# Causal attention: key tiles two at a time in one column section, and row maxima by two reductions with the sign put on by ScalarE's copy

**Profiler page.** How to read it: one execution, slowest core, us unless ns; L and a number is a source line. 1 busy time by engine, 2 the same in 40 slices (tenths; PEclk the granted TensorE clock), 3 DMA queues, 4 the chain that set the end, 5 groups by cost and what they waited for, 6 DMA issues and landing times.

```text
span 1741.7 us, 24932 instructions
## 1 busy us (share of the span) xinstructions
PE 1583.3 (91%) x8674; PEld 934.4 (54%) x8674; DVE 1152.0 (66%) x2496; ACT 773.3 (44%) x1611; POOL 872.7 (50%) x724
## 2 busy tenths in 40 slices
PE   4899999995899999999899999999999999899876
PEld 3787777774445444444444444444444444433655
DVE  7566666642886777777767777777777777700566
ACT  4323222321015565565555555655555556567211
POOL 0000000002016677677766767767667768767541
PEclk8999999998557999999999999999999999989988
DMA  5455665456930044115205403503504500131898
GB/s 181 133 177 168 193 194 186 142 168 166 221 84 20 19 91 122 32 48 125 73 20 113 113 19 80 144 14 82 140 14 92 127 28 19 53 107 31 258 333 290
DMA packets 109979, 201.37 MB, mean 116 GB/s; under 512 B 14368, under 2 KB 32288, under 8 KB 108832
## 3 DMA queue, kind: packets, MB, share of 16 engines
q1 hardware_dynamic: 98768, 177.79, 37.3%
q10 hardware_dynamic: 11088, 22.02, 3.8%
HBM read 123.22 MB, written 76.28 MB: 115 GB/s over the span
## 4 chain that ended last, share of the span: by engine, by line
PE 70%; DVE 14%; DMA 5%; issue 4%; ACT 2%; POOL 2%; SPq 1%; ACTq 0%; POOLq 0%; DVEq 0%
PE psO L1280 15%; PE psS L1257 15%; PE psM L1232 12%; PE psP L1174 10%; PE psL L1286 6%; PE psP L1187 5%; DMA gr<-gate 3%; DVE psM L1024 3%; PE psP L1198 3%; DVE mx L1027 3%; DVE mmax L1040 2%; PE psT L1129 2%; PE psL L1295 2%; POOL acc L718 2%; ACT Pb L837 1%
## 5 line engine op out<-in xcount | busy, mean ns | idle before, releaser
L837 ACT ACTIVATE Pb<-psS 128x512 f32<-128x512 f32 (+3 forms) x1101 | 504.9, 531 | 399.2 <-PE psS L1257 382.5
L718 POOL TENSOR_TENSOR acc<-acc,Pb 128x1024 f32<-128x1024 f32 (+2 forms) x308 | 597.4, 1970 | 131.9 <-PE psO L1280 101.2
L1027 DVE TENSOR_REDUCE mx<-psM 128x1 f32<-128x512 f32 x722 | 458.5, 683 | 181.7 <-PE psM L1232 181.6
L1232 PE MATMUL psM<-Ks,Qs 96*128 96x512 f32 (+3 forms) x1218 | 441.7, 398 | 71.1 <-DVE mx L1027 26.4
L1257 PE MATMUL psS<-Qs,Ks 97*128 97x512 f32 (+1 forms) x1223 | 474.8, 408 | 12.4 <-ACT Pb L837 6.6
L1257 PEld LDWEIGHTS psS<-Qs,Ks 97*128 97x128 f32 x1223 | 231.8, 195 | 286.7 <-issue 128.0
L1232 PEld LDWEIGHTS psM<-Ks,Qs 96*128 96x128 f32 x1218 | 235.0, 199 | 141.0 <-DVE mx L1027 55.5
L1024 DVE CUSTOM_DVE_ANT_0 psM<-psM,negm 128x128 f32<-128x128 f32 (+3 forms) x496 | 234.4, 524 | 102.0 <-PE psM L1232 101.5
L1280 PE MATMUL psO<-Pb,Vs 128*32 128x512 f32 (+3 forms) x2304 | 278.4, 555 | 6.1 <-POOL Pb L701 6.1
L701 POOL TENSOR_SCALAR_AFFINE_SELECT Pb<-Pb 128x256 f32<-128x256 f32 x240 | 94.7, 407 | 172.5 <-ACT Pb L837 170.4
L665 POOL TENSOR_TENSOR rstd<-ve,mhalf 128x4 f32<-128x4 f32 x16 | 16.1, 1009 | 322.5 <-DVE ve L926 322.5
(11 more groups left out here) (109 smaller groups left out, 1784.1 us busy)
## 6 DMA issues: line engine op xcount, KB each, us to landing
Qs<-q_hi SPq DMA_DIRECT2D x32, 512.0 KB, 12.9
Ks<-k_hi SPq DMA_DIRECT2D x32, 512.0 KB, 10.9
xt<-in_L_attn_x SPq DMA_DIRECT2D x8, 1024.0 KB, 6.1
q_hi<-st_hi SPq DMA_DIRECT2D x32, 256.0 KB, 3.1
q_lo<-st_lo SPq DMA_DIRECT2D x32, 256.0 KB, 3.1
k_hi<-st_hi SPq DMA_DIRECT2D x32, 256.0 KB, 4.0
k_lo<-st_lo SPq DMA_DIRECT2D x32, 256.0 KB, 4.3
v_quad<-vs SPq DMA_DIRECT2D x32, 256.0 KB, 3.3
```

Source lines behind the costliest of these rows:

```text
L718: g.tensor_tensor(to[:, :, o:], to[:, :, o:], Pb[s % RING][:, heads, o:], ALU.add).then_inc(sum_done, 1)
L837: a.activation(weights(s, h)[:, o:], score_bank(s * HQ + h, last)[:, o:], ACT.Exp, scale=SCALE).then_inc(exp_done, 1)
L1027: ins = v.tensor_reduce(flat[:, heads, slots], bank[:, 0:ns * w].rearrange("p (a b c) -> p a b c", a=nh, c=w), AX.X, ALU.max)
L1232: ins = t.matmul(bank[:, z * w:(z + 1) * w], Q[0:STACK, h, tile * P:(tile + 1) * P], K[0:STACK, h, k0:k0 + w], start=(z == 0), stop=(z == ...
```

**Old kernel.**

| what | value |
|---|---|
| median of three runs | 1740.84 us |
| the profiled execution's own time | 1743.55 us |
| its span | 1741.7 us |
| PE busy | 1583.3 us (91%) |
| DVE busy | 1152.0 us (66%) |
| ACT busy | 773.3 us (44%) |
| POOL busy | 872.7 us (50%) |
| chain that ended last | PE 70%, DVE 14%, DMA 5%, issue 4%, ACT 2%, POOL 2% |
| granted TensorE clock, 600 to 1000 us | 0.97 |

**Task.**

```python
B, T, D, H = 2, 2048, 512, 16            # Dh = 32
xn = layernorm(x)
q, k, v = (xn @ W).reshape(B, T, H, Dh)  # for W in Wq, Wk, Wv
scores = einsum('bthd,bshd->bhts', q, k)
mask = tril(ones((T, T)))
scores = scores * mask                   # masked scores are 0, not -inf
attn = softmax(scores / T ** 0.5)
out = einsum('bhts,bshd->bthd', attn, v).reshape(B, T, D)
g = silu(layernorm(xn, gamma, beta) @ ternary(weight).T + bias)
result = x + (out @ Wo) * g
```

**Patch.** The order on TensorE becomes: scores of s+1, scores of s+2, values of s, values of s+1. The maxima's share of a step goes with the scores of the step one ahead instead of two. mx gets six slots for a tile instead of four. The fifth holds 0, but -1e30 for the last row of the sequence; the sixth holds 0; two reductions, over five and over six slots, take the place of a reduction, a max and two negations. ScalarE's copy becomes a multiplication by -1.

```diff
+MXC = CT + 2
-                banks.append(([(h, i, f * CW, CW)], slice(h, h + 1), slice(i * CT + f, i * CT + f + 1)))
+                banks.append(([(h, i, f * CW, CW)], slice(h, h + 1), slice(i * MXC + f, i * MXC + f + 1)))
...
-            g.memset(zrow[:], 0.0).then_inc(const_c, 1)
-            pool.wait_ge(const_c, 4)
-            g.affine_select(out=zrow[:], in_=zrow[:], compare_op=ALU.is_gt, fill=-BIG, base=P - 1,
-                            pattern=[[0, HQ], [0, NT]], channel_multiplier=-1).then_inc(const_c, 1)
-            pool.wait_ge(const_c, 5)
-            g.memset(zrow[:, :, 0:NT - 1], 0.0).then_inc(const_c, 1)
+            masks_none = mx[:].rearrange("p (h t) c -> p h t c", h=HQ)[:, :, NT - 1, CT]
+            g.affine_select(out=masks_none, in_=masks_none, compare_op=ALU.is_gt, fill=-BIG, base=P - 1,
+                            pattern=[[0, HQ]], channel_multiplier=-1).then_inc(const_c, 1)
...
-                        a.copy(mrow[half][i][:], all_banks[max_bank(n)][0:HQ * HALF, 0:P]).then_inc(mrow_done, 1)
+                        a.mul(mrow[half][i][:], all_banks[max_bank(n)][0:HQ * HALF, 0:P], -1.0).then_inc(mrow_done, 1)
...
-                    if s >= 2:
-                        max_rows(max_share(qn, s - 2, h))
+                    if s >= 1:
+                        max_rows(max_share(qn, s - 1, h))
...
-                v.tensor_reduce(mred[:, cols].rearrange("p (h t) -> p h t", h=HQ),
-                                mx[:].rearrange("p (h t) c -> p h t c", h=HQ)[:, :, tiles, :], AX.X, ALU.max).then_inc(mred_done, 1)
-                dve.wait_ge(mred_done, 2 * e + 1)
-                v.tensor_tensor(mmax[:, cols].rearrange("p (h t) -> p h t", h=HQ), mred[:, cols].rearrange("p (h t) -> p h t", h=HQ),
-                                zrow[:, :, tiles], ALU.max).then_inc(mred_done, 1)
-                dve.wait_ge(mred_done, 2 * e + 2)
-
-                v.tensor_scalar(mneg[:, at:at + HQ * HALF], mmax[:, cols], -1.0, None, ALU.mult).then_inc(mneg_done, 1)
-                v.tensor_scalar(mneg[:, at + HQ * HALF:at + 2 * HQ * HALF], mmax[:, cols], 0.0, -1.0, ALU.max, ALU.mult).then_inc(mneg_done, 1)
+                slots = mx[:].rearrange("p (h t) c -> p h t c", h=HQ)[:, :, tiles, :]
+                for i in range(2):
+                    top = mtop[:, at + i * HQ * HALF:at + (i + 1) * HQ * HALF].rearrange("p (h t) -> p h t", h=HQ)
+                    v.tensor_reduce(top, slots[:, :, :, 0:CT + 1 + i], AX.X, ALU.max).then_inc(mtop_done, 1)
...
-                run(1, (qn, par), None)
-                for s, (c, j) in enumerate(STEPS):
-                    if s + 2 < NSTEP:
-                        run(s + 2, (qn, par), s)
-                    elif s + 2 > NSTEP and more:
-                        run(0, (qn + 1, 1 - par), s)
+                def ahead(s, slots):
+                    if s < NSTEP:
+                        run(s, (qn, par), slots)
+                    elif more:
+                        run(s - NSTEP, (qn + 1, 1 - par), slots)
                     else:
-                        run(None, None, s)
+                        run(None, None, slots)
+
+
+                for gr, (c, j) in enumerate(GROUPS):
+                    s = 2 * gr
+                    ahead(s + 1, s)
+                    ahead(s + 2, s + 1)
                     values(s)
+                    values(s + 1)
```

More of the change, by code:

```diff
@@ L60, in max_banks @@
                 part = tiles[a:a + per]
-                slots = [i * CT + (i + 1) // CT for i in part]
+                slots = [i * MXC + (i + 1) // CT for i in part]
                 heads = CW // (w * len(part))
@@ L64, in max_banks @@
                     banks.append(([(h + x, i, (i + 1) // CT * CW, w) for x in range(heads) for i in part],
-                                  slice(h, h + heads), slice(slots[0], slots[-1] + 1, CT * CT + 1)))
+                                  slice(h, h + heads), slice(slots[0], slots[-1] + 1, CT * MXC + 1)))
     return banks
@@ L273, in build @@
         negm = sbuf(pc, "negm", [P, CW], BF16)
[L274 to L278, removed]
+        mx = sbuf(pc, "mx", [P, HQ * NT, MXC], F32)
+        mtop = sbuf(pc, "mtop", [P, 2 * HQ * NT], F32)
         mrow = [[sbuf(pc, f"mrow{half}_{i}", [HQ * HALF, P], F32R) for i in range(2)] for half in range(2)]
@@ L347, in build @@
         const_c = sem("const_c")
-        FOR_MAXIMA, FOR_SCORES = 6, 8
+        FOR_MAXIMA, FOR_SCORES = 4, 6
         kq_low = [sem(f"kq_low{i}") for i in range(2)]
@@ L355, in build @@
         mx_done = sem("mx_done")
-        mred_done = sem("mred_done")
-        mneg_done = sem("mneg_done")
+        mtop_done = sem("mtop_done")
         mrow_done = sem("mrow_done")
@@ L677, in _ @@
             pool.wait_ge(const_c, 3)
-            g.memset(zrow[:], 0.0).then_inc(const_c, 1)
-            pool.wait_ge(const_c, 4)
-            g.affine_select(out=zrow[:], in_=zrow[:], compare_op=ALU.is_gt, fill=-BIG, base=P - 1,
-                            pattern=[[0, HQ], [0, NT]], channel_multiplier=-1).then_inc(const_c, 1)
-            pool.wait_ge(const_c, 5)
-            g.memset(zrow[:, :, 0:NT - 1], 0.0).then_inc(const_c, 1)
+            masks_none = mx[:].rearrange("p (h t) c -> p h t c", h=HQ)[:, :, NT - 1, CT]
+            g.affine_select(out=masks_none, in_=masks_none, compare_op=ALU.is_gt, fill=-BIG, base=P - 1,
+                            pattern=[[0, HQ]], channel_multiplier=-1).then_inc(const_c, 1)
             pool.wait_ge(const_c, FOR_MAXIMA)
             g.memset(Ks[0][MROW:MROW + 1, :, :].bitcast(F32), 1.0).then_inc(const_c, 1)
-            pool.wait_ge(const_c, 7)
+            pool.wait_ge(const_c, 5)
             g.memset(Ks[1][MROW:MROW + 1, :, :].bitcast(F32), 1.0).then_inc(const_c, 1)
@@ L1022, in maxima @@
                                 part = bank[:, z * w:(z + 1) * w]
-                                slot = tile * CT + k0 // CW
+                                slot = tile * MXC + k0 // CW
                                 ins = v.tensor_tensor_reduce(out=part, in0=part, in1=negm[:, CW - w:], scale=1.0, scalar=-3e38,
@@ L1033, in row_maxima @@
             def row_maxima(m, half):
-                e, tiles, cols = 2 * m + half, slice(half * HALF, (half + 1) * HALF), slice(half * HQ * HALF, (half + 1) * HQ * HALF)
+                tiles = slice(half * HALF, (half + 1) * HALF)
                 at = 2 * half * HQ * HALF
                 dve.wait_ge(mx_done, START + m * NMB + (NMB if half else NLOW))
-                v.tensor_reduce(mred[:, cols].rearrange("p (h t) -> p h t", h=HQ),
-                                mx[:].rearrange("p (h t) c -> p h t c", h=HQ)[:, :, tiles, :], AX.X, ALU.max).then_inc(mred_done, 1)
-                dve.wait_ge(mred_done, 2 * e + 1)
-                v.tensor_tensor(mmax[:, cols].rearrange("p (h t) -> p h t", h=HQ), mred[:, cols].rearrange("p (h t) -> p h t", h=HQ),
-                                zrow[:, :, tiles], ALU.max).then_inc(mred_done, 1)
-                dve.wait_ge(mred_done, 2 * e + 2)
-                v.tensor_scalar(mneg[:, at:at + HQ * HALF], mmax[:, cols], -1.0, None, ALU.mult).then_inc(mneg_done, 1)
-                v.tensor_scalar(mneg[:, at + HQ * HALF:at + 2 * HQ * HALF], mmax[:, cols], 0.0, -1.0, ALU.max, ALU.mult).then_inc(mneg_done, 1)
+                slots = mx[:].rearrange("p (h t) c -> p h t c", h=HQ)[:, :, tiles, :]
+                for i in range(2):
+                    top = mtop[:, at + i * HQ * HALF:at + (i + 1) * HQ * HALF].rearrange("p (h t) -> p h t", h=HQ)
+                    v.tensor_reduce(top, slots[:, :, :, 0:CT + 1 + i], AX.X, ALU.max).then_inc(mtop_done, 1)
             def reciprocals(b):
@@ L1221, in max_scores @@
                         at = (2 * half + i) * HQ * HALF
-                        pe.wait_ge(mneg_done, 2 * (2 * m + half) + i + 1).then_inc(pe_waited, 1)
-                        t.transpose(bank[0:HQ * HALF, 0:P], mneg[:, at:at + HQ * HALF].bitcast(F32), ident[:]).then_inc(M_full, 1)
+                        pe.wait_ge(mtop_done, 2 * (2 * m + half) + i + 1).then_inc(pe_waited, 1)
+                        t.transpose(bank[0:HQ * HALF, 0:P], mtop[:, at:at + HQ * HALF], ident[:]).then_inc(M_full, 1)
                         continue
```

**Effect.** The kernel now needs 2.6% less time.

| | before | after |
|---|---|---|
| median, us | 1737.89 (1729.87 to 1741.97, 4 runs) | 1691.69 (1690.88 to 1692.17, 4 runs) |
| span of the profiled execution, us | 1741.7 | 1689.8 |
| VectorE busy, us | 1152.0 | 1089.7 |
| granted TensorE clock, 600 to 1400 us | 0.97 | 1.00 |

The ratio is 0.9739, 95% interval 0.97 to 0.9778: 46 us faster. Forecast were 1680 us and faster, range 1650 to 1712.

A forecast was written before the change was run, and what follows sets the result against it. The prediction took TensorE to bound the attention stage, with 70% of the chain of waits. Row maxima (45 us) and sections (15 us) together gave 60 us: 1680 us expected, between 1650 and 1712.

The forecast's parts named there:

- main term: Row maxima on VectorE: two small reductions replace max and negations, giving VectorE 64 us back, 45 us on TensorE's path.
- The sections: TensorE's order: 160 pairs of turns fewer at 0.3 us, 48 us, of which 15 us left after waits in eight-score bursts.
- The way to slower: Eight-score bursts starve banks and second-tile values wait for GpSimd's masks: 1888 us, at half that 1768; slower given 0.07.

The follow-up runs named there:

- bursts of seven: Changed kernel with the last head's scores of the second step put between the two steps' values, as many sections as before: 1698.61 us, ratio 0.9744.

**Why the prediction was right in its main term and wrong in the second.**

**The main cause.** The gain comes from the row maxima: with them alone changed the kernel took 1690.44 us against 1742.25, ratio 0.970 (0.9665 to 0.974); with the order alone changed 1742.07, ratio 1.000 (0.998 to 1.002). Before, the max of two 128x32 operands and the negations behind it were held up by GpSimd's 2.36 us additions. They run sixteen times, once for each half of a quad's tiles. In fourteen of the sixteen pairs of max and negation at least one was held: nine times the max (2.68 to 4.38 us), and five times the first negation (2.80 us), where the max had got in at a border between two additions. Meanwhile TensorE ran out of banks for the maxima's scores, stood idle for up to 3.8 us and came back at half its clock. The small operations occupied VectorE for 65 us in all (38.1 + 19.2 + 7.8), the reduction ahead of them for 4.6. Two reductions of 0.33 us do the same and aren't held up.

**That GpSimd holds them up, and not their number or their waits.** The prediction took this from one row, a 4.38 us max beside running additions. The runs bear it out: a useless 128x32 max put behind the two reductions of the changed kernel lasted 2.14 us on average and made the kernel take 1722.62 us; the same line ahead of them, where it began just before the border of two additions, lasted 0.25 us and the kernel took 1691.91. Behind the reductions, but with no addition running, it lasted 0.18 us. With four small reductions and two waits on their results in place of two reductions, each took 0.19 to 0.34 us and the kernel 1696.35 us. The Trainium skill states under "SBUF — State Buffer", section "Who interferes with whom", that a VectorE operation with two SBUF inputs contends with a GpSimd operation that reads SBUF, that `tensor_scalar` can enter a two-port mode and then contends too, both over ports that the two engines share, and that `tensor_reduce` never does. The traces agree: up to 4.38 us for the max, up to 2.81 for the first negation, and 0.32 to 0.34 for every one of the changed kernel's 32 reductions. That the negations ran in such a mode no run here shows.

**The size of this term.** Forecast were 64 us of VectorE's time, 45 of them on TensorE's path, and nothing for the clock. Measured were 60 us of VectorE and, from the run of the row maxima alone, 52 us of time (45 to 58 by its interval). The sum was put about right, but it is made up otherwise, and that the two errors offset each other was luck. In that run a quad took 131.7 us instead of 138.8: 4.7 us less idle time on TensorE, which is 38 us over eight quads or 2.4 for each of the sixteen times, not 2.8; and 2.4 us less busy time for the same matmuls, which is 19 us over eight quads, where the forecast had zero. That is the clock: in six quads of the kernel before TensorE worked 41.6 us at 0.50, against 6.7 us in that run, which is worth 2.9 us a quad. (The two come to 57 us and not 52: the six quads counted are those in the middle, and that the first and the last have less to gain is not shown.)

**The sections.** This step failed. The new order halves the changes between full matmuls and 32-column value matmuls. The prediction priced the turns into and out of a column section at 0.3 us, 48 us in all, and left 15 us of it after waits in the bursts. The order alone changed gave 0 (3.3 us either way by its interval). Two full-width steps took 7.00 us before and 7.07 after. Two terms of it were mis-sized. A turn into and out of a section costs 0.1 to 0.2 us of TensorE's busy time, not 0.3. With the old order and the new row maxima a quad was busy 129.2 us (0.6 of it the clock), with the new order 127.2, and with the old number of sections in bursts of seven 131.1, for twenty sections; the ends of matmuls are modelled, so this price is rough. And the waits take it back: against the old order the new one saves 1.4 us of busy time in a quad beside the clock and adds 2.4 us of idle time; against the bursts of seven it saves 3.9 and adds 2.5. Three banks each for scores and maxima are short for bursts of eight. Where the maxima have full width, TensorE makes a score with its maxima matmul each 0.47 us (score matmuls began at 1014.26 and 1014.73 us; the 0.41 us that the prediction used stand in the kernel before beside maxima matmuls of three quarters of the width). ScalarE needs 4.06 us for eight, 0.51 each, and VectorE 4.27 us for seven reductions, 0.61 each. So VectorE is the slower one there, and the last maxima matmuls of such a burst come 0.59 us apart. TensorE's waits for exps rose from 5.4 to 26.3 us in 800.

**The way to slower.** The forecast's worst case was that masks for the second tile come late from GpSimd. TensorE's waits for them came to 6.9 us before the value matmuls in the changed kernel's whole span, as against 6.1 before. This did not happen, and the prediction had given a slower kernel a chance of 0.07.

**The total.** 45 + 15 = 60 us were forecast and 46 measured. Of the two terms the first held in its sum, the second came to nothing, and its 15 us are about what is missing. The row maxima alone gave 52 us beside their own runs of the kernel before, and both changes 46 beside theirs; the intervals overlap, so no difference between the two is shown.

**What to carry to other kernels.**

A tiny VectorE operation whose mean is eight times that of its neighbour (2384 ns against 286) may be waiting for something: look at what GpSimd does in that microsecond, and try the same result with an operation that shows no such stretching, here `tensor_reduce` in place of a max and two multiplications. Fewer turns between kinds of matmul were worth nothing here, where consumers with few banks set the pace: compare the time of one repeated step in clean stretches, not the count of turns. And an added operation tests a suspected collision only if it is placed where it collides: move it by less than a microsecond before calling its cost nil.

**What the runs showed of the hardware that wasn't expected.**

- A held VectorE operation doesn't always get in at the next border between GpSimd's additions. Fourteen of the useless maxes began 0.27 to 0.39 us into an addition; twelve of them ended 2.04 to 2.13 us later, with that addition, and two missed that border and lasted 4.43 us. In the kernel before, maxes lasted 0.19 to 0.34 us (seven), 2.68 (two) or 4.36 to 4.38 (seven), and one that began at 1003.76 ended at 1008.14, when a run of additions and the two masks behind it were over.
- Moving one useless 0.2 us operation by two instructions, about 0.65 us, sixteen times in a kernel, cost 31 us (1691.91 to 1722.62 by the medians, each beside its own runs of the kernel before: ratios 0.9726 and 0.9913), because the stage repeats almost exactly, so a bad phase is met in every quad.
